# One-hots of a block in two operations, degrees summed on GpSimd during the attention, two attention chunks of the adjacency kept in SBUF

### What does this kernel compute?

```python
def _L0_gnn_ref(x, edge, W, a):            # graph attention
    h = x @ W
    src, dst = edge[0], edge[1]
    s = h @ a[:f_out]
    t = h @ a[f_out:]
    logit = s[src] + t[dst]
    e = jnp.exp(-leaky_relu(logit, 0.2))
    rowsum = segment_sum(e, src, num_segments=n)
    h_prime = segment_sum(e[:, None] * h[dst], src, num_segments=n)
    return relu(h_prime / rowsum[:, None])

def _L1_gnn_ref(x, ...):                   # mean network, later in the kernel
    dst, src = edge_index[0], edge_index[1]
    deg = segment_sum(ones, dst, num_segments=n)
    deg = maximum(deg, 1.0)[:, None]
    for l in range(3):
        agg = segment_sum(h[src], dst, num_segments=n) / deg
        h = relu(agg @ W_agg[l] + h @ W_self[l] + b_hid[l])

edge_index = stack([src, dst])
x = x + _L0_gnn_ref(_layernorm(x), edge_index, ...)
x = x + _L0_ffn_ref(...)
x = x + _L1_gnn_ref(_layernorm(x), ..., edge_index)
x = x + _L1_ffn_ref(...)
```

### What does the change do?

The one-hots of a block are written in two operations, signalled once. ScalarE copies one group of transposed rows and VectorE three. The degree matmuls and additions leave the matrix stage. The store of each block also writes the columns of chunks 0 and 1 into the attention's two chunk buffers in SBUF, which are allocated earlier, and the attention's first reads are gone. In the attention GpSimd folds each chunk over its 25 row blocks into `deg_cols` with six additions, TensorE multiplies that with ones before the chunk's last group, and VectorE waits for it and takes the maximum with 1. A chunk buffer is refilled only when its fold is done as well.

```diff
@@ -374,7 +374,9 @@
         srcf, dstf = keep["srcf"], keep["dstf"]
         quot, rest, wrest, tmp = (s.sb(n, [B, EP]) for n in ("quot", "rest", "wrest", "tmp"))
         quot_b, wrest_b = s.sb("quot_b", [B, EP], BF16), s.sb("wrest_b", [B, EP, 2], BF16)
-        oh_q, oh_w = s.sb("oh_q", [B, EP, NB], BF16), s.sb("oh_w", [B, EP, NB + 1], BF16)
+        room = io["a_chunk"][:].rearrange("p k b n -> p (k b n)").bitcast(BF16)
+        oh_q = room[:, 0:EP * NB].rearrange("p (e q) -> p e q", q=NB)
+        oh_w = room[:, EP * NB:EP * (2 * NB + 1)].rearrange("p (e w) -> p e w", w=NB + 1)
         blk = s.sb("blk", [B, W, NB])
...
@@ -565,19 +567,14 @@
         oh_lo, oh_code = (s.sb(n, [EW, 2, WB, P], BF16) for n in ("oh_lo", "oh_code"))
         ai = s.sb("ai", [B, 2, NB, B], F16)
         at = s.sb("at", [B, 2, N], F16)
-        degs = s.sb("degs", [B, NB])
-        dinv = s.sb("dinv", [B, NB])
-        dinv_t = s.sb("dinv_t", [NB, B])
         count = [s.ps(f"count{i}", [P, CB, B]) for i in range(3)]
         turned = [s.ps(f"turned{i}", [B, 8, P], F16) for i in range(4)]
-        small = s.ps("small", [P, 2 * P + NB])
-        pdeg = small[0:B, 2 * P:]
-        pdt = small[0:NB, 0:B]
+        small = s.ps("small", [P, P])
         s_ata = s.sem("B_ata")
-        s_oh, s_mm, s_ai, s_tr, s_at, s_deg, s_degacc, s_fin = (
-            s.sem("B_" + n) for n in ("oh", "mm", "ai", "tr", "at", "deg", "degacc", "fin"))
+        s_oh, s_mm, s_ai, s_tr, s_at = (s.sem("B_" + n) for n in ("oh", "mm", "ai", "tr", "at"))
         s_store = [s.sem(f"B_store{i}") for i in range(2)]
-        s_dinv = s.sem("B_dinv")
+        s_sp = s.sem("B_sp")
+        a_chunk, s_part = io["a_chunk"], io["s_part"]
         lo_v = keep["lo"][:].rearrange("e (b w) r -> e b w r", w=WB)
         code_v = keep["code"][:].rearrange("e (b w) r -> e b w r", w=WB)
         at_rows = io["AT_dram"].rearrange("(b j) i -> b j i", j=B)
...
-        act_groups, dve_groups = (1, 2), (0, 3)
+        act_groups, dve_groups = (2,), (0, 1, 3)
         NA, ND = len(act_groups), len(dve_groups)
...
@@ -636,33 +633,25 @@
 
                     if not first:
                         dve.wait_ge(s_mm, NG * (jb - 1))
-                    for a, b in wgroups:
-                        for oh, code in ((oh_lo, lo_v), (oh_code, code_v)):
-                            ins = v.tensor_tensor(oh[:, k, a:b, :].rearrange("e w (n r) -> e w n r", r=2),
-                                                  bc(code[:, jb, a:b, :], P // 2, 2),
-                                                  bc(c["iota"][:].rearrange("e (n r) -> e n r", r=2), b - a, 1), ALU.is_equal)
-                        ins.then_inc(s_oh, 1)
+                    for oh, code in ((oh_lo, lo_v), (oh_code, code_v)):
+                        ins = v.tensor_tensor(oh[:, k].rearrange("e w (n r) -> e w n r", r=2),
+                                              bc(code[:, jb, :, :], P // 2, 2),
+                                              bc(c["iota"][:].rearrange("e (n r) -> e n r", r=2), WB, 1), ALU.is_equal)
+                    ins.then_inc(s_oh, 1)
 
                 def rows(jb, k, first, half):
 
                     if not first:
-                        dve.wait_ge(s_store[k], 32 * half)
-                        dve.wait_ge(s_deg, jb - 1)
+                        dve.wait_ge(s_store[k], 64 * half)
                     for i in dve_groups:
                         a, b = tgroups[i]
                         dve.wait_ge(s_tr, NT * jb + i + 1)
                         v.tensor_copy(at[:, k, a * B:b * B].rearrange("j (h n) -> j h n", n=B),
                                       turned[i][:, 0:b - a, 0:B]).then_inc(s_at, 1)
 
-                def degrees(jb, k, first, half):
-                    dve.wait_ge(s_deg, jb + 1)
-                    dve.wait_ge(s_degacc, jb + 1)
-                    v.tensor_tensor(degs[:], pdeg, degs[:], ALU.add).then_inc(s_degacc, 1)
-
-                v.memset(degs[:], 0.0).then_inc(s_degacc, 1)
                 how = dve.value_load(captured, min_val=0, max_val=M)
                 with dve.If(how == M):
-                    over_blocks(dve, (4, one_hots), (2, rows), (1, degrees))
+                    over_blocks(dve, (4, one_hots), (2, rows))
                 with dve.If(how != M):
...
@@ -711,8 +691,7 @@
                 def rows(jb, k, first, half):
 
                     if not first:
-                        act.wait_ge(s_store[k], 32 * half)
-                        act.wait_ge(s_deg, jb - 1)
+                        act.wait_ge(s_store[k], 64 * half)
                     for i in act_groups:
                         a, b = tgroups[i]
...
@@ -741,7 +720,7 @@
 
                 def windows(i, jb, k):
                     a, b = wgroups[i]
-                    pe.wait_ge(s_oh, NG * jb + i + 1)
+                    pe.wait_ge(s_oh, jb + 1)
                     if i >= 3 or not (isinstance(jb, int) and jb == 0):
                         pe.wait_ge(s_ai, before(jb, i))
                     for w in range(a, b):
@@ -760,17 +739,6 @@
                         mm = t.transpose(turned[i][:, h - a, 0:B], ai[:, k, h, :], c["ident_h"][0:B, 0:B])
                     mm.then_inc(s_tr, 1)
 
-                def degree(i, jb, k):
-                    if i == 0:
-                        pe.wait_ge(s_at, ND * (jb + 1))
-                        pe.wait_ge(s_ata, NA * (jb + 1))
-                        pe.wait_ge(s_degacc, jb + 1)
-                    a, b = tgroups[i]
-                    for h in range(a, b):
-                        mm = t.matmul(pdeg[:, h:h + 1], at[:, k, h * B:(h + 1) * B], c["ones_h"][0:B, :], start=True, stop=True)
-                    if i == NT - 1:
-                        mm.then_inc(s_deg, 1)
-
                 def piece(part, i):
                     return lambda jb, k, first, half: part(i, jb, k)
 
...
@@ -779,8 +747,8 @@
 
                     over_blocks(pe, *[(ahead, piece(part, i)) for ahead, part, i in (
                         (3, windows, 0), (2, turned_rows, 0), (3, windows, 1), (2, turned_rows, 1),
-                        (3, windows, 2), (2, turned_rows, 2), (3, windows, 3), (2, turned_rows, 3), (1, degree, 0),
-                        (3, windows, 4), (1, degree, 1), (3, windows, 5), (1, degree, 2), (3, windows, 6), (1, degree, 3))])
+                        (3, windows, 2), (2, turned_rows, 2), (3, windows, 3), (2, turned_rows, 3),
+                        (3, windows, 4), (3, windows, 5), (3, windows, 6))])
                 with pe.If(how != M):
                     with pe.Fori(0, NB) as jb:
...
@@ -812,26 +775,37 @@
 
             @block.sync
             def _(sp):
+                def store(jb, k):
+                    split_dma(sp, at_rows[jb], at[:, k, :], s_store[k])
+                    for q in range(2):
+                        first, w = ATT_FIRST[q] * B, ATT_SIZE[q] * B
+                        sp.dma_start(a_chunk[:, q, bass.ds(jb, 1), 0:w], at[:, k:k + 1, first:first + w]).then_inc(s_store[k], 16)
+
+                for q in range(2):
+                    first, w = ATT_FIRST[q] * B, ATT_SIZE[q] * B
+                    sp.dma_start(s_part[:, q, 0:w], bc(io["s_dram"][first:first + w], B, 0)).then_inc(s_sp, 16)
                 how = sp.value_load(captured, min_val=0, max_val=M)
                 with sp.If(how == M):
                     with sp.Fori(0, 12) as h:
                         for k in range(2):
                             sp.wait_ge(s_at, ND * (2 * h + k + 1))
                             sp.wait_ge(s_ata, NA * (2 * h + k + 1))
-                            split_dma(sp, at_rows[2 * h + k], at[:, k, :], s_store[k])
+                            store(2 * h + k, k)
                     sp.wait_ge(s_at, ND * NB)
                     sp.wait_ge(s_ata, NA * NB)
-                    split_dma(sp, at_rows[NB - 1], at[:, 0, :], s_store[0])
-                    sp.wait_ge(s_store[0], 32 * 13)
-                    sp.wait_ge(s_store[1], 32 * 12)
+                    store(NB - 1, 0)
+                    sp.wait_ge(s_store[0], 64 * 13)
+                    sp.wait_ge(s_store[1], 64 * 12)
                 with sp.If(how != M):
                     with sp.Fori(0, NB) as jb:
                         sp.wait_ge(g_at, jb + 1)
-                        split_dma(sp, at_rows[jb], at[:, 0, :], s_store[0])
-                    sp.wait_ge(s_store[0], 32 * NB)
-                sp.wait_ge(s_fin, 4)
-                sp.dma_start(io["dinv_dram"].rearrange("(b n) -> b n", n=B), dinv_t[:]).then_inc(s_dinv, 16)
-                sp.wait_ge(s_dinv, 16)
+                        store(jb, 0)
+                    sp.wait_ge(s_store[0], 64 * NB)
+                sp.wait_ge(s_sp, 32)
+
+
+ATT_SIZE = [3, 4, 3, 4, 3, 4, 4]
+ATT_FIRST = [sum(ATT_SIZE[:n]) for n in range(NC)]
 
 
 def graph_attention(nc, io, c, X, outer):
...
@@ -842,10 +816,8 @@
     HW = D + 1
     with Space(nc, outer) as s:
         h1, t_bias = io["h1"], io["t_bias"]
-        s_part = s.sb("s_part", [B, 2, CN])
```

(85 more changed lines are left out.)

### Where does the old version spend its time?

One profiled execution on the slowest core, in us unless ns is written; L12 is line 12 of the kernel. 1 busy time (PEld: TensorE's weight loads), 2 busy tenths in 40 slices (PEclk: granted clock), 3 DMA queues, 4 the chain that ended last, 5 costly groups with the idle time before them and its releaser, 6 DMA issues. The chain is left out here.

```text
span 1630.4 us, 26419 instructions
## 1 busy us (share of the span) xinstructions
PE 1311.6 (80%) x9443; PEld 966.8 (59%) x9443; DVE 861.2 (53%) x1569; ACT 730.1 (45%) x1102; POOL 163.9 (10%) x205
## 2 busy tenths in 40 slices
PE   2658886699997509999428489999999999975797
PEld 2438886699997505777317445555555555454465
DVE  8479894599994327887169302212212222246454
ACT  0538996688883207777238501111111100122574
POOL 1200000000001250111343400000000000021110
PEclk9978887799998558999768789999999999975898
DMA  7003444944700154431320386556556556310011
GB/s 199 16 1 97 134 134 141 186 100 69 153 11 2 49 176 142 154 136 43 92 55 1 63 169 128 103 116 134 108 105 135 120 104 124 77 37 2 15 35 35
DMA packets 131224, 150.82 MB, mean 93 GB/s; under 512 B 10624, under 2 KB 122574, under 8 KB 130380
## 3 DMA queue, kind: packets, MB, share of 16 engines
q1 hardware_dynamic: 122412, 139.02, 37.0%
q0 software_dynamic: 8736, 10.77, 2.3%
HBM read 115.81 MB, written 34.22 MB: 92 GB/s over the span
## 5 line engine op out<-in xcount | busy, mean ns | idle before, releaser
L1764 PE MATMUL pa<-a_chunk,parts 125*128 125x500 f16 (+1 forms) x2100 | 404.1, 353 | 27.5 <-DMA a_chunk<-AT_dram 24.4
L1764 PEld LDWEIGHTS pa<-a_chunk,parts 125*128 125x128 f16 x2100 | 204.7, 98 | 219.7 <-DMA a_chunk<-AT_dram 24.4
L1861 DVE TENSOR_TENSOR rows_all<-pa,dinv_all 128x500 f32<-128x500 f32 (+1 forms) x42 | 26.2, 623 | 290.3 <-PE pa L1764 290.3
L1837 ACT ACTIVATE rows_all<-rows_all,bias,inv_all 128x500 f32<-128x500 f32 (+1 forms) x42 | 29.6, 751 | 325.1 <-DVE rows_all L1870 325.1
L977 PE MATMUL acc<-h,e_hi 125*125 125x257 f16 x1250 | 145.6, 276 | 15.6 <-ACT e_hi L908 15.6
L977 PEld LDWEIGHTS acc<-h,e_hi 125*125 125x125 f16 x1250 | 140.8, 138 | 15.8 <-ACT e_hi L908 15.8
L707 ACT ACTIVATE ai<-count 125x500 f16<-125x500 f32 (+1 forms) x175 | 106.5, 775 | 27.1 <-PE count L748 26.8
L900 ACT ACTIVATE et<-s_part,t_bias 125x500 f32<-125x500 f32 (+1 forms) x175 | 101.0, 653 | 15.3 <-DMA s_part<-s_dram 12.9
L954 DVE SCALAR_TENSOR_TENSOR et<-et,a_chunk 125x2500 f32<-125x2500 f32 (+1 forms) x35 | 86.6, 2475 | 26.6 <-DMA a_chunk<-AT_dram 26.6
L908 ACT ACTIVATE e_hi<-et 125x2500 f16<-125x2500 f32 (+1 forms) x35 | 72.1, 2061 | 43.0 <-DVE et L954 22.6
L943 DVE TENSOR_TENSOR e_lo<-et,e_hi 125x2500 f16<-125x2500 f32 (+1 forms) x35 | 86.8, 2479 | 5.9 <-PE acc L984 3.5
(11 more groups left out here) (421 smaller groups left out, 2178.3 us busy)
## 6 DMA issues: line engine op xcount, KB each, us to landing
a_chunk<-AT_dram SPq DMA_DIRECT2D x16, 2734.4 KB
a_chunk<-AT_dram SPq DMA_DIRECT2D x11, 2050.8 KB
AT_dram<-at SPq DMA_DIRECT2D x25, 683.6 KB
w<-in_L_ffn_w SPq DMA_DIRECT2D x16, 1024.0 KB, 8.6
a_chunk<-AT_dram SPq DMA_DIRECT2D x16, 317.4 KB
buf_dram<-zeros SPq DMA_DIRECT2D x4, 1024.0 KB, 14.5
xe<-buf_dram SPq DMA_DIRECT2D x8, 512.0 KB
ybuf_dram<-yo POOLq DMA_DIRECT2D x24, 128.0 KB, 5.1
```

Of the source, the lines that this page charges most:

```text
L1764: mm = t_.matmul(pa[ch.k][m][:, 0:ch.nb * B], parts[l % 2][:, q, j, m * P:(m + 1) * P], a_chunk[:, ch.k, j, 0:ch.nb * B], start=(begin and ...
```

### What were the times without the change?

| | value |
|---|---|
| time, median of 3 | 1633.08 us (1627.21 to 1633.55) |
| profiled execution, its own time | 1631.97 us |
| its span | 1630.4 us, mean granted clock 0.886 |
| TensorE, VectorE, ScalarE, GpSimd busy | 1311.6, 861.2, 730.1, 163.9 us |
| 240 to 260 us (matrix): TensorE, VectorE, ScalarE busy | 17.99, 17.63, 19.32 of 20 us, clock 0.90 |
| 280 to 290 us (between the stages) | 0.00, 2.11, 5.27 of 10 us, clock 0.50 |
| 320 to 330 us (attention) | 3.80, 8.64, 5.84 of 10 us, clock 0.53 |
| 350 to 400 us (attention) | 50.00, 48.79, 42.07 of 50 us, clock 1.00 |
| last copies into `at`; first product of the attention; its last matmuls | burst from 267.44 us; at 287.68 us; between 510 and 515 us |

### Faster or slower?

Change in run time: +6.2%.

The changed kernel takes 1732.96 us (median of 4 runs, 1729.76 to 1737.62) against 1633.32 us: a ratio of 1.0622, 95% interval 1.0583 to 1.0661. The profiled execution has a span of 1734.2 us against 1630.4 us, 103.8 us more; the medians differ by 99.6 us.

What follows compares the result with a forecast made beforehand. The prediction had VectorE pacing the matrix build and GpSimd and VectorE, taking turns, bounding the attention. Its terms, -10 - 9 + 127 + 5 = +113 us, gave 1746 us, range 1700 to 1795 us.

Steps and rivals of the forecast that it cites:

- VectorE takes over the pace of the matrix stage: Matrix stage: one ScalarE copy moves to VectorE, which then sets about 5.1 us per block; -10 us over 25 blocks.
- The attention starts another 9 us sooner: Ahead of the attention: the first two chunks are no longer read back from DRAM; 9 us of VectorE's wait go.
- GpSimd and VectorE take turns: Attention: GpSimd's additions and VectorE's operations on two SBUF operands never overlap; 160 + 181 = 341 us, +127 us with handovers.
- GpSimd's share is 160 us: Attention: folding adds 75,000 elements per partition on GpSimd at 2.13 ns each, about 160 us.
- some 80 handovers take 8 us: Attention: passing between GpSimd and VectorE some 80 times adds 8 us, making 349 us.
- The degree matmuls stand at nothing in the sum: Attention: degree matmuls and VectorE's wait for them got no term; only the faster case counted them, at some 10 us.
- the way to the other side: Attention: GpSimd and VectorE overlap, degree matmuls cost some 10 us, a second chunk wait goes (-12 us); about 1612 us; faster 7%.
- 5 us for a lower clock: Attention: TensorE, idle through additions of 6 to 13 us, loses granted clock after them; +5 us.

### Why was the prediction right, and which terms were off?

The forecast was 1746 us in a range of 1700 to 1795 us, slower; 1732.96 us were measured, 6.2% above the kernel before. The main cause of the measured outcome: GpSimd's 42 additions, which fold the adjacency into degrees during the attention, and VectorE's operations that read two SBUF operands run in turns and not together. VectorE's three such kinds of operation need 181 us in the attention and took 308 us beside the additions. With the additions alone left out, and every wait kept, the kernel took 1612.2 us, 121 us less. With the same additions made on data that nobody waits for, it took 1733.51 us, so that it was the work and not the waiting for it. With fills in place of the additions, 144 us of them, it took 1613.36 us, so GpSimd's being busy does not cost the time; that the additions' reads do is argued, as fills differ from additions in more than that.

Step by step:

- *VectorE takes over the pace of the matrix stage, which falls from 5.5 to 5.1 us per block, -10 us.* Direction right, the size off: from the first block to the last, 24 steps, ScalarE's copies into `at` ran for 140 us before and 121 us after, a gain of 19 us. The pace of 5.5 us was that of blocks at a granted clock of 1.00, and 11 of the 24 steps before took 6.4 to 7.5 us at 0.73 to 0.77. After the change three steps did (none to three in the four other kernels that were run). An estimate from these steps: some 14 us came from the pace at a clock of 1.00, 5.45 us before and 4.84 us after in the mean, some 8 us from fewer blocks at the lower clock, and the shorter last step took 2 us of it back. Which engine sets the pace is not as forecast either: over 22 blocks ScalarE was busy for 4.8 us a block and VectorE for 4.6 us, so ScalarE stayed the fuller one, and VectorE's load only came up to it. What made the lower clock rarer no run tried; the change took 625 matmuls off TensorE, which was busy for 92.7 us of the 132 us from 118 to 250 us after it, and for 130.7 of 150 us before.
- *The attention starts another 9 us sooner, as two chunks need no read.* From the end of the last copy into `at` to the first product passed 16.4 us before (271.3 to 287.7 us) and 11.5 us after (253.1 to 264.6 us): 5 us, not 9. After the last copies 8.9 us went by until the first exponential, in which the last stores landed (now 214 KB more per block, into the chunk buffers). The two terms together, -19 forecast, were -23.
- *GpSimd and VectorE take turns, so that 341 us must pass where 222 did.* Right in kind, and the term that decides. A 1.48 us operation of VectorE under which an addition of 0.63 us took 1.43 us was enough to tell it. The changed kernel shows it at every addition: one of 3000 elements that was listed for 8.29 us ended 6.4 us after the operation of VectorE ahead of it, and the operations of VectorE ended 2.0 us after an addition, about their own length. The Trainium skill, "SBUF — State Buffer", section "SBUF: two separate sides", has the rule: the pair of ports that both engines use is "an **exclusive lock**, not a bandwidth split", for VectorE's operations with two SBUF inputs against GpSimd's that read SBUF. By that rule fills, which read no SBUF, cost VectorE nothing; the trace agrees, with VectorE's means at 2478 and 2479 ns beside 144 us of fills.
- *GpSimd's share is 160 us, and some 80 handovers take 8 us.* Both too large. 2.13 ns per element came from an fp32 addition; the first addition of a fold reads fp16, half of all elements, and 4500 of them took 8.69 us, 1.93 ns each. The fp32 additions did take 2.13 ns (the 6.4 us for 3000 elements above). With both rates the 75,000 elements are 152 us, an estimate. VectorE was drawn out by 127 us; the rest must have run while VectorE waited or did something that doesn't collide. No run shows a price of a handover: with 2.13 and 1.93 ns per element and 2.0 us for an operation of VectorE that is listed at 2.1 us alone, nothing is left for one.
- *The degree matmuls stand at nothing in the sum* (the way to the other side had them at some 10 us). This step failed. They stand between the last group but one and the last of each chunk, VectorE may not begin the next chunk until they are done, and so it can lose its lead over TensorE seven times. VectorE waited 29.6 us for them in the changed kernel. Without additions, leaving out the matmuls and the waits around them took the kernel from 1612.2 to 1595.16 us: 17 us. What they cost beside the additions no run shows. The attention took the 354 us that the sum had (341 + 8 + 5), and that is partly luck: the two engines' shares come to 152 + 181 = 333 us, and the other 21 us, with those waits among them, took the place of terms that were too large or are not shown.
- *5 us for a lower clock.* The clock did fall, 0.96 to 0.82 in the attention, but TensorE then waited 109 us for VectorE, and no run shows that the clock cost time in the attention by itself. With the additions gone it was 0.98.

The other side, 1612 us if the two engines overlapped, is what was measured when GpSimd had nothing to add. The rest of the change does bring time: without the additions the kernel is 1.1% faster than the one before (0.8 to 1.3%), and without the additions, the degree matmuls and their waits 2.3% (2.0 to 2.7%), where the degrees would still have to come from somewhere.

### What carries over to other kernels?

Before work goes to GpSimd because it is idle, look at which operands VectorE reads at that time: if VectorE is near its limit with operations on two SBUF tensors, a GpSimd addition is for the most part taken from it (127 us of the 152 here), and a long addition (11.5 us here) holds such an operation, and what waits for it, for as long. One pair of overlapping rows in a trace, each compared with its usual length, can tell whether two kinds of operation exclude each other. And a small operation that a leading engine must wait for can cost more than its own length: six us of matmuls, with the waits around them, cost 17.

### What did the runs show of the hardware that was not expected?

- GpSimd's additions and VectorE's operations on two SBUF operands alternate strictly. Neither is starved: VectorE, with its operations back to back, still let GpSimd in after each, and was then held for the whole of the addition (13.42 us for an operation of 2.1 us).
- VectorE's statistics of `X`, which read one operand, were not held: three took 1.08 us under a GpSimd addition, and all 25 came to 8.9 us before and after.
- GpSimd's two-input addition takes 1.93 ns per element from fp16 to fp32 (4500 in 8.69 us), and 2.13 ns in fp32 (6400 in 13.65 us). The Trainium skill, "GPSIMD Engine Reference", section "2.1 Instruction dispatch", has about 2.5 cycles per element as the floor of a two-input body; at the 1.2 GHz of its section "1. Specifications" that is an estimate of 2.08 ns. The addition in fp32 agrees, the one from fp16 took less than that floor, and there the measurement decides.
- A blocked operation counts as busy. VectorE's busy time in the attention rose from 192 to 320 us without any added work of that size; only the mean of an operation, held against the same operation before, showed that it stood.
- While the matrix was built, the kernel before took 5.4 to 5.5 us for a block at a granted clock of 1.00 and 6.4 to 7.5 us at 0.73 to 0.77, and ScalarE, which was busy all the time at 1.00 (10.89 of 10.89 us), was busy for 12.18 of 13.18 us at 0.74. After the change the same held: 4.6 to 5.3 us and 6.4 to 6.6 us.
- TensorE's granted clock fell to 0.77 from 300 to 350 us, where it was busy for 27.7 of 50 us in bursts between GpSimd's additions.
